# Where a two-layer block waits at its stage boundaries, and where a retention's first inputs are split

## The diff under test

TensorE's waits in front of every stage are kept for attention and experts only, and without the one for a retention's output (`t_od`). A head waits for the attention's and the retention's output before its first logits. A retention waits for the experts' products (`m_y`) and the head's results (`z_y`, `r_ev`) before its first `products`, after its first projections and transposes. The first layer's experts wait for the retention's output before their second `gate_and_up`. Where a retention follows experts, its first two splits (`chunk_hi`, `chunk_lo`) are issued in the experts' loop, at the round behind the last group.

```diff
--- before.py
+++ after.py
@@ -371,6 +371,7 @@
         end_group = {k: n + n_groups[k[0]] for k, n in first_group.items()}
 
         groups_before = [max([end_group[k] for kind, k in ORDER[:n] if kind == "M"] + [0]) for n in range(len(ORDER))]
+        retained_before = [sum(len(k) for kind, k in ORDER[:n] if kind == "R") for n in range(len(ORDER))]
         heads_before = [sum(kind == "L" for kind, k in ORDER[:n]) for n in range(len(ORDER))]
 
         assert [l for l, _ in mix_order] == [0, 0, 1, 1]
@@ -880,6 +881,10 @@
                                       ye[:, k % YE, :].rearrange("p (t d) -> p t d", d=D)).then_inc(e_out[k % YE], 16)
                     if n > first:
                         step(work)
+                    if n == end and coming[at] is not None:
+
+                        chunk_hi(coming[at], 0)
+                        chunk_hi(coming[at], 1)
                 rest(work)
 
             def chunk_hi(b, i):
@@ -983,8 +988,6 @@
                 chunks = [(b, i) for b in batches for i in range(NT)]
 
                 if not begun(at):
-                    chunk_hi(*chunks[0])
-                    chunk_hi(*chunks[1])
                     for j in range(4):
                         take_half(*chunks[0], j)
                     silu_v(*chunks[0])
@@ -1453,6 +1456,10 @@
                         tt(ye[:, k % YE, :].rearrange("p (t d) -> p t d", d=D), bank[4 + k % 2].rearrange("p (t d) -> p t d", d=D),
                            wrow[:, k % 4, :].unsqueeze(2).to_broadcast([P, GRP, D]), ALU.mult).then_inc(m_y, 1)
                     step(work)
+                    if n == end and coming[at] is not None:
+
+                        chunk_lo(coming[at], 0)
+                        chunk_lo(coming[at], 1)
                 rest(work)
 
             def chunk_lo(b, i):
@@ -1543,8 +1550,6 @@
                 chunks = [(b, i) for b in batches for i in range(NT)]
 
                 if not begun(at):
-                    chunk_lo(*chunks[0])
-                    chunk_lo(*chunks[1])
                     rope(*chunks[0], 0)
                     rope(*chunks[0], 1)
                     decayed(*chunks[0])
@@ -1737,7 +1742,8 @@
                             attend(g - 1)
                 attend(g)
 
-            def mixture(key):
+            def mixture(key, at):
+                retained = retained_before[at]
                 layer, h = key
                 f = W[layer]
                 first, end = first_group[key], end_group[key]
@@ -1768,6 +1774,9 @@
                     pe.wait_ge(m_xT, n + 1)
                     if n >= 2:
                         pe.wait_ge(m_hm, n - 1)
+                    if layer == 0 and n == first + 1 and retained:
+
+                        pe.wait_ge(t_od, NT * retained)
                     ps = gate_up_ps(layer, n)[0]
                     weights = gu[layer][:].rearrange("p e f -> p (e f)")
                     for t in range(GRP):
@@ -1893,6 +1902,11 @@
                         ins.then_inc(xT_ps[1], 1)
 
                 def logits1(b):
+                    if b == first:
+
+                        pe.wait_ge(a_od, NT * B)
+                        if retained_before[at]:
+                            pe.wait_ge(t_od, NT * retained_before[at])
                     if first:
 
                         pe.wait_ge(z_y, 2 * first - (b == first))
@@ -1949,6 +1963,10 @@
                 project(*chunks[1], 1)
                 for j in range(4):
                     transpose_half(*chunks[0], j)
+
+                pe.wait_ge(m_y, groups_before[at])
+                pe.wait_ge(z_y, 4 * heads_before[at])
+                pe.wait_ge(r_ev[1], 2 * heads_before[at])
                 for m, (b, i) in enumerate(chunks):
                     n = b * NT + i
                     more = m + 1 < len(chunks)
@@ -2006,34 +2024,32 @@
             project_v(0, 0)
             project_v(0, 1)
             pe.wait_ge(r_ev[0], 1)
-            through, retained_so_far = 0, 0
+            through = 0
             for at, (kind, k) in enumerate(ORDER):
 
-                if through:
+
+                if through and kind in "AM":
                     pe.wait_ge(a_od, NT * through)
                     pe.wait_ge(a_vs, 2 * min(B, through + 1))
                     pe.wait_ge(r_got[0], through)
-                if groups_before[at]:
-                    pe.wait_ge(m_y, groups_before[at])
-                if heads_before[at] and not (kind == "L" and ORDER[at - 1][0] == "L"):
-                    pe.wait_ge(z_y, 4 * heads_before[at])
-                    pe.wait_ge(r_ev[1], 2 * heads_before[at])
-                if retained_so_far:
-                    pe.wait_ge(t_od, NT * retained_so_far)
+                if kind in "AM":
+                    if groups_before[at]:
+                        pe.wait_ge(m_y, groups_before[at])
+                    if heads_before[at]:
+                        pe.wait_ge(z_y, 4 * heads_before[at])
                 if kind == "A":
                     attention(k)
                     through += len(k)
                 elif kind == "M":
                     for n in ({0: (1,), 1: (2, 3, 4)}[k[0]] if k[1] == 0 else ()):
                         pe.wait_ge(s_w[n], 16 * (3, 14, 2, 2)[n - 1])
-                    mixture(k)
+                    mixture(k, at)
                 elif kind == "L":
                     if k == 0:
                         pe.wait_ge(s_w[2], 16 * 14)
                     head(k, at)
                 else:
                     retention(k, at)
-                    retained_so_far += len(k)
 
 
 _INS = ['L0_attn_X', 'L0_attn_W_Q', 'L0_attn_W_K', 'L0_attn_W_V', 'L0_ffn_router_w', 'L0_ffn_router_b',
```

## The computation

```python
    xn = _layernorm(x, axis=-1)
    s = _L0_attn_ref(xn, L0_attn_W_Q, L0_attn_W_K, L0_attn_W_V)
    g = _silu(_L0_ffn_ref(xn, ...))
    x = x + s * g
    xn = _layernorm(x, axis=-1)
    s = _L1_attn_ref(xn, ...)
    g = _silu(_L1_ffn_ref(xn, ...))
    x = x + s * g
...
        # in _L1_attn_ref, the retention
        Q = _rope(_to_scores(X_Q, W_Q))
        K = _rope(_to_scores(X_Q, W_K))
        V = _to_scores(X_Q, W_V)
        Q, K, V = (jax.nn.silu(Q), jax.nn.silu(K), jax.nn.silu(V))
        D = jnp.where(diff >= 0, GAMMA ** jnp.maximum(diff, 0).astype(jnp.float32), 0.0)
        A = jnp.einsum('bhqc,bhkc->bhqk', Q, K)
        A = A * D
        A = jnp.swapaxes(A, -2, -1)
        out = A @ V
        out = out.sum(axis=1)
...
        # in _L1_ffn_ref, the shared expert
        z = swiglu(xf, Ws1, Ws2, Ws3)
        return (y + z).reshape(B, S, D)
```

## Where the time went without the edit

| what | value |
|---|---|
| time, median of 3 runs | 1738.94 us (1730.71 to 1741.49) |
| the profiled execution | 1734.16 us, its span 1732.3 us |
| PE (TensorE matmul) busy | 1606.0 us, 93% |
| PEld (TensorE weight load) busy | 1417.4 us, 82% |
| DVE (VectorE) busy | 1113.4 us, 64% |
| ACT (ScalarE) busy | 965.0 us, 56% |
| POOL (GpSimd) busy | 1023.0 us, 59% |
| chain that ended last | PE 67%, DVE 13%, DMA 8%, POOL 5%, issue 4%, ACT 3% |

### Profiler output for the unedited kernel

One profiled execution on the slowest core, in us unless ns is written; L12 is line 12 of the kernel. 1 busy time (PEld: TensorE's weight loads), 2 busy tenths in 40 slices (PEclk: granted clock), 3 DMA queues, 4 the chain that ended last, 5 costly groups with the idle time before them and its releaser, 6 DMA issues.

```text
span 1732.3 us, 33454 instructions
## 1 busy us (share of the span) xinstructions
PE 1606.0 (93%) x11440; PEld 1417.4 (82%) x11440; DVE 1113.4 (64%) x2774; ACT 965.0 (56%) x1689; POOL 1023.0 (59%) x926
## 2 busy tenths in 40 slices
PE   5999998999999899899989997989988789999997
PEld 4777776977799799888977987888988779989897
DVE  4555753546587689766766887656755545766766
ACT  3555553346676576336745744547644446666665
POOL 0000573048667405727877607778888788888882
PEclk9999998999999999999999999999999989999999
DMA  3533434555713302467463206981359973443351
GB/s 111 215 128 129 149 108 170 146 161 171 203 60 103 123 2 69 126 170 154 110 212 117 71 4 179 257 237 51 83 119 251 245 165 77 66 87 77 53 107 25
DMA packets 239842, 220.48 MB, mean 127 GB/s; under 512 B 20928, under 2 KB 207680, under 8 KB 239680
## 3 DMA queue, kind: packets, MB, share of 16 engines
q1 hardware_dynamic: 114720, 116.84, 22.4%
q0 software_dynamic: 58112, 63.75, 17.7%
q10 hardware_dynamic: 66848, 37.76, 7.2%
HBM read 102.38 MB, written 115.88 MB: 126 GB/s over the span
## 4 chain that ended last, share of the span: by engine, by line
PE 67%; DVE 13%; DMA 8%; POOL 5%; issue 4%; ACT 3%; SPq 0%; ACTq 0%; DVEq 0%; POOLq 0%
PE psum L1682 6%; PE psum L1671 6%; PE psum L1775 6%; PE psum L1853 6%; POOL yk L661 5%; PE psum L1843 5%; DMA xe<-rows_in 5%; PE psum L1879 4%; PE psum L1832 4%; PE psum L1864 4%; PE psum L1872 4%; PE psum L1834 4%; PE psum L1833 4%; PE psum L1799 3%; PE psum L1733 3%
## 5 line engine op out<-in xcount | busy, mean ns | idle before, releaser
L661 POOL DMA_INDIRECT yk<-rows_out,slots x384 | 549.9, 1432 | 235.6 <-DMA rows_out<-ye 116.0
L626 POOL DMA_INDIRECT rows_in<-sc,slots x384 | 400.0, 1042 | 118.9 <-issue 90.1
L999 ACT ACTIVATE qT<-psum 128x512 f32<-128x512 f32 x256 | 139.1, 595 | 136.5 <-PE psum L1843 136.3
L1487 DVE TENSOR_TENSOR v<-psum,causal 128x512 f32<-128x512 f32 x128 | 87.8, 690 | 158.5 <-PE psum L1853 158.2
L900 ACT COPY xT<-psum 128x512 f32<-128x512 f32 x256 | 145.1, 594 | 75.7 <-PE psum L1834 68.6
L1832 PE MATMUL psum<-w_hi,x_hi 128*128 128x512 f32 x384 | 169.9, 442 | 10.2 <-DVE x_lo L1463 9.5
L621 POOL COPY sc<-wk 128x4 f32<-128x4 f32 x96 | 28.1, 293 | 241.7 <-DVE wk L1210 119.1
L1775 PE MATMUL psum<-gu,xeT 128*128 x928 | 160.5, 318 | 0.0
L859 ACT COPY xeT<-psum 128x512 f32<-128x512 f32 x116 | 68.0, 586 | 162.0 <-PE psum L1764 161.0
L1834 PE MATMUL psum<-w_hi,x_lo 128*128 128x512 f32 x384 | 153.4, 399 | 0.0
L1833 PE MATMUL psum<-w_lo,x_hi 128*128 128x512 f32 x384 | 152.7, 398 | 0.0
(11 more groups left out here) (192 smaller groups left out, 3358.3 us busy)
## 6 DMA issues: line engine op xcount, KB each, us to landing
xe<-rows_in SPq DMA_DIRECT2D x116, 264.0 KB
rows_out<-ye ACTq DMA_DIRECT2D x116, 256.0 KB
rows_in<-gu SPq DMA_DIRECT2D x44, 480.0 KB
sc<-d_xn POOLq DMA_DIRECT2D x32, 256.0 KB, 3.8
d_xn<-xn SPq DMA_DIRECT2D x13, 512.0 KB, 3.5
rows_in<-sc,slots POOLq DMA_INDIRECT x384
yk<-rows_out,slots POOLq DMA_INDIRECT x384, 3.6
rows_in<-gu SPq DMA_DIRECT2D x11, 432.0 KB, 6.2
```

Of the source, the lines that this page charges most:

```text
L626: nc.gpsimd.indirect_dma_start(rows_in[layer][part_h], bass.IndirectOffsetOnAxis(ap=slots[layer][b][:, j:j + 1], axis=0), sc[at][:, t, :], ...
L661: nc.gpsimd.indirect_dma_start(back_place(layer, b)[:, t, :], None, rows_out[layer][part_of(b)], bass.IndirectOffsetOnAxis(ap=slots[layer] ...
```

## Measured

New time over old: 0.9875, so faster.

The changed kernel took 1715.4 us (median of 4 runs, 1711.92 to 1718.01), the kernel before 1740.22 us beside it (4 runs, 1730.71 to 1745.5). The ratio is 0.9875, with a 95% interval of 0.9844 to 0.9906: faster by 1.25%. The medians lie 24.8 us apart; by the ratio it is some 22 us, and the text goes by the ratio. In a second comparison, the same kernel gave 0.9891 (0.9856 to 0.9926), some 19 us.

A forecast was written before the change was run, and what follows sets the result against it. TensorE was taken to bound the kernel, standing still at stage boundaries. Gains of 6, 3, 2.1 and 3 us sum to 14 us; less 3 us given back, 11 us (0.6%) remain: 1728 us, range 1717 to 1739 us.

The forecast's parts named there:

- Idle time in front of the three retentions behind experts: Where a retention follows experts, TensorE's wait for the first chunk's split should go: three times 2.0 us, 6 us.
- The waits of the heads behind attention or retention: Heads that follow a retention no longer wait for its last output before their transposes: 2.1 us in two waits.
- The starts of experts behind a retention: Experts after a retention can read their table's entries while its output is taken: 1 us per start, 3 us.
- The slower matmuls: Matmuls at 0.63 instead of 0.40 us after the idle experts-to-retention boundaries: half counted, about 1 us each, 3 us.
- 3 us given back in waits for the experts' rows: Second layer's experts also wait for rows, 34.0 us in all, so an earlier start is partly given back: 3 us off.

## Afterwards

### Why the prediction had the mechanism right and the size too small

The measured gain is some 22 us (1740.22 to 1715.4 us, ratio 0.9875, 0.9844 to 0.9906), and 19 us in a second comparison; the forecast was 11 us and 1728 us, with a range of 1717 to 1739 us that ends just above the measured 1715.4 us. By the ratio, 0.9875 of the 1738.94 us from which the forecast counted is 1717.2 us, just inside the range's lower end. It had given faster by over 1% a chance of 0.13.

The main cause, shown by runs: TensorE no longer stands still at nine stage boundaries, 17.0 us of idle time in all. With it went some of the time at TensorE's lower clock, by an estimate worth another 6.5 us. The largest single part is one wait. Experts that follow a retention used to wait at their very beginning until VectorE had taken the retention's last output. With that wait alone moved or dropped the kernel gained 0.54% (ratio 0.9946, 9.4 us); with all of the change but that, 0.59% (ratio 0.9941, 10.2 us).

Step by step:

- Idle time in front of the three retentions behind experts, forecast as 6 us: right, it fell from 6.2 to 0.2 us. It took both edits. With the split alone, TensorE waited for the experts' last product instead, the idle time stayed at 3.2 us, and no gain could be measured (0.9997); with the waits alone, it waited for the split and stayed at 6.2 us.
- The waits of the heads behind attention or retention, forecast as 2.1 us: right as idle time, 2.6 us of it went. What that is worth in the kernel's time no run shows by itself: all moved waits together, without the split, took off 11.0 us of idle time with the heads' and gained 0.57% (0.9943), the experts' wait alone took off 8.4 us and gained 0.54%.
- The starts of experts behind a retention, counted as 1 us each, 3 us: this term was mis-sized. It was 8.4 us (2.56, 3.90 and 1.91 us before, none after). The forecast counted roughly the load of the experts' table alone. With only this load moved ahead of the waits, the three idle times fell by 1.12 to 1.16 us each, the 1.1 us that the load takes, and the kernel gained 0.3% (ratio 0.9968, 0.9942 to 0.9995). The other 4.9 us were the wait for VectorE, longest at the start where VectorE first had a batch's slots to work out. The forecast priced all three from the one with 1.91 us of idle time, the shortest; the waits of these transposes in the trace before, 10.8 us in five with the longest 3.9 us, would have warned of it.
- The slower matmuls, counted as 1 us behind each of three retentions, 3 us, and nothing behind the experts' starts: probably too small. All matmuls together took 13.0 us less in the first profile and 7.6 us less in a second one (1606.0 against 1593.0 and 1598.4 us busy), but these are single executions. By the mean granted clock of all runs (0.976 before in 44, 0.979 after in 8) the time at the lower clock fell by 13 us, with a 95% interval of about 7 us to either side. Half of that is some 6.5 us of matmul time, 3 to 10 us, as an estimate from 2.4 and 1.2 GHz. With the experts' wait alone removed it fell by 9 us (5 us to either side), with all of the change but that by nothing (7 us to either side). So the part that can be told from noise lies with the experts' starts, which this term left out. In the traces the six stretches of 12 us around the starts of experts and retentions held 27.6 us at 1.2 GHz before and 3.6 us after.
- 3 us given back in waits for the experts' rows: that wait rose from 34.0 to 39.5 us in the first trace of the changed kernel, but was 33.0 us in its second. Some giving back is seen, idle time as a whole fell by 9.2 us in the one and by 16.3 us in the other, where 17.0 us went at the boundaries; how much of it the change causes stays open.

The span of the first trace of the changed kernel is 22.2 us shorter, by 13.0 us of matmuls and 9.2 us of idle time; beside the 17.0 us gone at the boundaries that leaves 7.8 us of idle time come back elsewhere. That is what is left over and not a measured term.

That the lower clock around these starts followed the idle time, and not the other way round, is borne out by two runs that mirror each other. With only the experts' wait removed, the lower clock took 0.7 us at the experts' starts and 10.1 us at the retentions'; with only that wait kept, 10.1 us and 4.3 us. The match is not one to one: two starts with 2.1 and 2.4 us of idle time showed full clock, and one retention of the changed kernel with none in front of it, but a wait of 1.8 us within the experts shortly before, showed 3.4 us at the lower one. The Trainium skill, "TensorE: Matmul & The Clock Gate", section "What's actually happening", says that TensorE runs at half rate by default and that its activity releases the full rate; this trace agrees, with 0.63 us for a matmul behind an idle stretch and 0.40 us once it has run on. By the Trainium skill, the same page's section "Terms", the loss is half of the time spent at half rate; as an estimate that makes 12 us for the 24 us less in the six stretches.

### What to carry to other kernels

A wait at the beginning of a stage holds back everything behind it in that engine's queue, also loads of registers and work on banks (parts of the matmul accumulator) that were free long ago: put each wait where its own bank is first written, and look at every boundary of a kind, as the longest idle time of three was twice the one from which the forecast counted. Where two waits end close together, the second takes over most of what the first gives up: here the split alone took 3.0 us off the 6.2 us of idle time, and the kernel gained nothing that could be measured. On a kernel that TensorE bounds, count the idle time at every boundary that loses its gap, and give the slower matmuls behind it a range: take their size from many executions and not from one pair of traces, where it came out as 7.6 and as 13.0 us.

### What the runs showed of the hardware

- Much of what executions of one kernel differ by goes with TensorE's clock. In 31 runs of the kernel before (1727 to 1747 us) the granted clock lay between 0.972 and 0.980, and by a line fitted through them 1 us more at the lower clock goes with 0.46 us more in time.
- Around the six starts of experts and retentions of the kernel before, with 1.9 to 3.9 us of idle time, the lower clock held for 3.4 to 7.4 us of 12. Taking those gaps away took 24 us at the lower clock off these stretches in one pair of traces, but only some 13 us off whole executions on average.
- A load of 16 table entries into TensorE's registers took about 1.1 us of its queue. In front of matmuls already at hand it cost 1.12 to 1.16 us of idle time at each of three starts. In the changed kernel it runs beside the retention's last matmuls, as here beside those from 1247.77 to 1249.72, and these starts show no gap:

```profile
L1758 PEldq TENSOR_LOAD <-etab x1: 1149/1149/1149, 1248.0 to 1248.0; - x1
```
